# Edge loop of a graph attention layer: the sum of a batch moved one batch later, the queries behind the sums, bank registers loaded 16 at a time

**Trace summary.** The page is one execution under the profiler, slowest core; times in us unless marked ns, Lnnn a source line. Parts: engine busy times, 40 slices in busy tenths (PEclk is TensorE's granted clock), DMA queues, the critical chain, the costliest instruction groups (busy, mean ns, idle before and its releaser), DMA issues. The chain is left out here.

```text
span 1246.6 us, 22984 instructions
## 1 busy us (share of the span) xinstructions
PE 1004.6 (81%) x5857; PEld 736.2 (59%) x5857; DVE 777.0 (62%) x1479; ACT 461.3 (37%) x1146; POOL 606.8 (49%) x639
## 2 busy tenths in 40 slices
PE   3987857888888889898888888897898309999996
PEld 2766635555555556555555555564787307778885
DVE  4436336768778678787786786774444305777775
ACT  1222202434344334343343343434211105666563
POOL 4422356666576576676676765740222251322232
PEclk9897979989999899899998998997896559999998
DMA  6352576666676676666676766750425122444430
GB/s 217 118 111 109 187 250 198 183 190 204 175 208 187 191 207 179 195 204 184 193 208 178 211 177 191 206 144 1 134 79 180 55 80 72 110 119 123 131 78 2
DMA packets 90854, 192.35 MB, mean 154 GB/s; under 512 B 18100, under 2 KB 46393, under 8 KB 90750
## 3 DMA queue, kind: packets, MB, share of 16 engines
q0 software_dynamic: 41200, 120.02, 34.5%
q1 hardware_dynamic: 47268, 68.63, 17.4%
q10 hardware_dynamic: 2282, 2.37, 0.6%
HBM read 166.08 MB, written 28.66 MB: 156 GB/s over the span
## 5 line engine op out<-in xcount | busy, mean ns | idle before, releaser
L868 POOL DMA_INDIRECT kv<-kv_tab,index x440 | 453.5, 1031 | 228.3 <-issue 127.6
L1205 PE MATMUL ps_acc<-weighted,hot 128*128 128x264 f32 x880 | 311.4, 462 | 31.0 <-DVE weighted L1027 28.0
L943 ACT ACTIVATE accq<-ps_acc x441 | 171.5, 389 | 360.3 <-PE ps_acc L1205 295.7
L1153 PE MATMUL ps_q<-accq,hotT 128*128 x1320 | 192.5, 284 | 26.7 <-DVE run_b L1135 17.1
L1205 PEld LDWEIGHTS ps_acc<-weighted,hot 128*128 128x128 f32 x880 | 143.1, 204 | 83.2 <-issue 61.4
L1153 PEld LDWEIGHTS ps_q<-accq,hotT 128*128 128x128 bf16 x1320 | 126.2, 98 | 81.9 <-issue 38.2
L1091 DVE TENSOR_TENSOR prod<-kv,ps_q 128x1024 f32<-128x1024 f32 x110 | 133.6, 1215 | 46.3 <-PE ps_q L1153 36.1
L1027 DVE TENSOR_TENSOR weighted<-kv,probs 128x1024 f32<-128x1024 f32 x110 | 133.3, 1214 | 4.1 <-PE ps_acc L1205 4.1
L1099 DVE TENSOR_REDUCE scores<-prod 128x32 f32<-128x1024 f32 x110 | 133.2, 1211 | 2.9
L1618 POOL DMA_INDIRECT out_dram<-yb,token x32 | 51.1, 1596 | 169.5 <-DVE yb L1812 169.5
L1209 PEld LDWEIGHTS ps_acc<-ident 128*128 128x128 bf16 x440 | 45.0, 102 | 86.4 <-issue 63.1
(11 more groups left out here) (295 smaller groups left out, 1609.5 us busy)
## 6 DMA issues: line engine op xcount, KB each, us to landing
w_raw<-in_L_ffn_w_dram SPq DMA_DIRECT2D x16, 1024.0 KB, 5.4
rel_wide<-rel_rows SPq DMA_DIRECT2D x28, 512.0 KB, 4.5
kv<-kv_tab,index POOLq DMA_INDIRECT x440, 3.7
xnT_rows<-xnT_now SPq DMA_DIRECT2D x25, 256.0 KB, 2.3
kv_tab<-kv SPq DMA_DIRECT2D x25, 256.0 KB, 2.1
xT<-xnT_rows SPq DMA_DIRECT2D x25, 256.0 KB, 2.7
x_buf<-kv SPq DMA_DIRECT2D x8, 520.0 KB, 7.7
xb<-x_buf SPq DMA_DIRECT2D x8, 520.0 KB, 4.7
```

The costliest lines, as they stand in the source:

```text
L868: pool.indirect_dma_start(kv[:, BS * g % RING + m, :], None, kv_tab, bass.IndirectOffsetOnAxis(ap=index[:, g // BC % 2, column:column + 1] ...
L943: act.activation(t["acc"][:, tile, :], ps_acc[:, bank, 0:W], ACT.Copy).then_inc(flushed, 1)
L1153: last = pe.matmul(ps_q[:, m, :], hotT[:, g % BODY, m * P:(m + 1) * P], t["q3"][:, bass.ds((steps[m] >> 4) + part * D, D)], start=(part == ...
L1205: pe.matmul(ps_acc[:, bass.ds(bank, 1), 0:W], hot[:, g % 2, m * P:(m + 1) * P], weighted[:, g % 2, m, :], start=False, stop=True, skip_gro ...
```

**Old kernel.**

| | before |
|---|---|
| median of 3 runs | 1239.92 us (1236.62 to 1257.84) |
| the profiled execution | 1248.39 us, span 1246.6 us |
| TensorE matmul busy | 1004.6 us (81%) |
| VectorE busy | 777.0 us (62%) |
| GpSimd busy | 606.8 us (49%) |
| ScalarE busy | 461.3 us (37%) |
| granted TensorE clock, 250 to 750 us | 0.95 to 0.97 of full |

**Computes.**

```python
qkv = (x @ W_qkv + b_qkv).reshape(N, H, 3 * DH)      # N = 3125, H = 8, DH = 32
q, k, v = (qkv[..., :DH], qkv[..., DH:2 * DH], qkv[..., 2 * DH:])
scores = jnp.einsum('ehd,ehd->eh', k[src], q[dst]) * COEF
smax = jax.ops.segment_max(scores, dst, num_segments=N)
ex = jnp.exp(scores - smax[dst])
denom = jax.ops.segment_sum(ex, dst, num_segments=N)
probs = ex / jnp.maximum(denom[dst], 1e-20)
message = jax.ops.segment_sum(v[src] * probs[:, :, None], dst, num_segments=N)
out = jnp.concatenate([x, message.reshape(N, D)], axis=1) @ W_out + b_out
```

**Change tried.** Sums of a batch are made one batch later than its weighting (`SUM = LAG + 1`), so the loop has one batch more. The signal `summed` moves from the sum's matmul to the marking matmul behind it. ScalarE copies the four banks of a batch in a row, and copies the turned one-hots afterwards, not between them. TensorE's queries come after the columns that the softmax carries; registers are loaded 16 at a time every four batches, on TensorE between the sums and the queries, on ScalarE at the end of a batch. The rescaling of a bank moves with the sums to the last batch of a chunk.

```diff
+SUM = LAG + 1
...
-    BATCHES, TIMES = z.BATCHES, z.BATCHES + LAG
+    BATCHES, TIMES = z.BATCHES, z.BATCHES + SUM
...
-                    if first >= BODY and first % BODY == 0 or first == LAG:
-                        count = BS * min(BODY - first % BODY, TIMES - first)
-                        tables["tile"] = [None] * (BS * (first % BODY)) + load_table(
-                            act, f"old_tile{first}", t["done_tile"], at.batch(BS, -BS * LAG), count, 4 * NP - 1)
                     if ph == 1 and first > BC:
                         take_rise(at)
-                    for m in range(BS):
-                        if m == 2 and 0 <= g + 1 < BATCHES:
-                            take_hot(at.later(1), g + 1)
-                        if g >= 0:
-                            if g or m:
-                                act.wait_ge(summed, at.batch(BS, m - BS * LAG))
-                            tile = tables["tile"][first % BODY * BS + m]
-                            flush(at.batch(BS, m + 2 - BS * LAG), bass.ds(tile & 3, 1), bass.ds(tile >> 2, 1))
-                        if ph == 1 and first > BC and m == 1:
-                            take_exp(at)
+                    if first >= SUM:
+                        tiles = tables["tile"]
+                        for m in range(BS):
+                            if first > SUM or m:
+                                act.wait_ge(summed, at.batch(BS, m - BS * SUM))
+                            tile = tiles[(first - SUM) % BC * BS + m]
+                            flush(at.batch(BS, m + 2 - BS * SUM), bass.ds(tile & 3, 1), bass.ds(tile >> 2, 1))
                     if ph == 1 and first > BC:
+                        take_exp(at)
                         take_probs(at)
                         take_factor(at)
                     if 0 <= g + 1 < BATCHES:
+                        take_hot(at.later(1), g + 1)
                         take_sums(at.later(1), g + 1)
+                    if (first + 1 - SUM) % BC == 0 and first + 1 >= SUM and first + 1 < TIMES:
+                        count = BS * min(BC, TIMES - first - 1)
+                        tables["tile"] = load_table(act, f"old_tile{first}", t["done_tile"],
+                                                    at.batch(BS, BS - BS * SUM), count, 4 * NP - 1)
...
-                    if ph == 2 and g >= BC:
+                    if (first - SUM) % BC == 0 and first - SUM >= BC:
                         rescale(at, words)
...
                 def add_up(at, m, bank, fresh):
-                    g = at.first - LAG
-                    pe.matmul(ps_acc[:, bass.ds(bank, 1), 0:W], hot[:, g % 2, m * P:(m + 1) * P], weighted[:, g % 2, m, :],
-                              start=False, stop=True, skip_group_check=True).then_inc(summed, 1)
-
-                    pe.wait_ge(flushed, at.batch(BS, m + 2 - BS * LAG))
+                    pe.matmul(ps_acc[:, bass.ds(bank, 1), 0:W], hot[:, (at.first - SUM) % 2, m * P:(m + 1) * P],
+                              weighted[:, (at.first - SUM) % 2, m, :],
+                              start=False, stop=True, skip_group_check=True)
+                    pe.wait_ge(flushed, at.batch(BS, m + 2 - BS * SUM))
                     pe.matmul(ps_acc[:, bass.ds(fresh, 1), W:W + 2], t["ident16"][:, :], t["ident16"][:, 0:2],
-                              start=True, stop=True, skip_group_check=True)
+                              start=True, stop=True, skip_group_check=True).then_inc(summed, 1)
...
-                    if first % BODY == 0:
-                        count = BS * min(BODY, TIMES - first)
-                        tables["step"] = load_table(pe, f"step{first}", t["node_bank"], at.batch(BS, BS), count, highest)
...
-                    if g >= 0:
-                        pe.wait_ge(weighted_ready, at.batch(1, 1 - LAG))
-                        pe.wait_ge(hot_ready, at.batch(1, 1 - LAG))
-                        pe.wait_ge(sums_ready, at.batch(1, 1 - LAG))
-                        if ph == 2 and g >= BC:
+                    if first >= SUM:
+                        pe.wait_ge(weighted_ready, at.batch(1, 1 - SUM))
+                        pe.wait_ge(hot_ready, at.batch(1, 1 - SUM))
+                        pe.wait_ge(sums_ready, at.batch(1, 1 - SUM))
+                        if (first - SUM) % BC == 0 and first - SUM >= BC:
                             pe.wait_ge(scaled, at.chunk(1, -1))
...
+                    if ph == BC - 1 and first + 1 < TIMES:
+                        load_steps(first + 1)
+                    if softmax:
+                        carry_columns(at)
                     if ph == 1 and first > BC:
                         turn_back(at)
                         spread_rise(at)
                     if first + 1 < BATCHES:
                         expand(at.later(1), steps)
-                    if softmax:
-                        carry_columns(at)
```

More of the change, by code:

```diff
@@ L169, in gps_layer @@
             t["hselT"] = sb("hselT", [z.H, P])
-            t["node_bank"] = sb("node_bank", [1, z.SPAD + BS * (LAG + 1)], I32)
+            t["node_bank"] = sb("node_bank", [1, z.SPAD + BS * (SUM + 1)], I32)
             t["done_tile"] = sb("done_tile", [1, z.SPAD], I32)
@@ L610, in register_rows @@
                     dve.tensor_scalar(row0_at[:, :], row0[:, :], -1.0, None, ALU.add).then_inc(scale_rows, 1)
-                    behind = t["node_bank"][:, BS * (LAG + 1):BS * (LAG + 1) + z.STEPS]
+                    behind = t["node_bank"][:, BS * (SUM + 1):BS * (SUM + 1) + z.STEPS]
                     c.add(dve.tensor_reduce(words[:, :], packed[:, :, :], AX.X, ALU.add))
@@ L774, in edge_stage @@
     COEF = 1.0 / DH ** 0.5
-    BATCHES, TIMES = z.BATCHES, z.BATCHES + LAG
+    BATCHES, TIMES = z.BATCHES, z.BATCHES + SUM
     BC = CH // BS
-    LAPS = BATCHES // BODY - 3
-    assert BC == 4 and BODY == 2 * BC and LAG == 6 and LAPS > 0
+    assert BC == 4 and BODY == 2 * BC and LAG == 6
     with ExitStack() as st:
@@ L964, in body @@
                         mixes[first]()
-                    if first == LAG:
+                    if first == SUM:
                         act.wait_ge(banks_clear, 1)
-                    if first >= BODY and first % BODY == 0 or first == LAG:
-                        count = BS * min(BODY - first % BODY, TIMES - first)
-                        tables["tile"] = [None] * (BS * (first % BODY)) + load_table(
-                            act, f"old_tile{first}", t["done_tile"], at.batch(BS, -BS * LAG), count, 4 * NP - 1)
                     if ph == 1 and first > BC:
                         take_rise(at)
-                    for m in range(BS):
-                        if m == 2 and 0 <= g + 1 < BATCHES:
-                            take_hot(at.later(1), g + 1)
-                        if g >= 0:
-                            if g or m:
-                                act.wait_ge(summed, at.batch(BS, m - BS * LAG))
-                            tile = tables["tile"][first % BODY * BS + m]
-                            flush(at.batch(BS, m + 2 - BS * LAG), bass.ds(tile & 3, 1), bass.ds(tile >> 2, 1))
-                        if ph == 1 and first > BC and m == 1:
-                            take_exp(at)
+                    if first >= SUM:
[5 more added lines that the diff above has]
+                            flush(at.batch(BS, m + 2 - BS * SUM), bass.ds(tile & 3, 1), bass.ds(tile >> 2, 1))
                     if ph == 1 and first > BC:
+                        take_exp(at)
                         take_probs(at)
@@ L1010, in rescale @@
                     chunk = at.first // BC - 1
-                    if at.i is not None:
-                        bank = (words[(chunk - 1) % 2] >> (at.i * 2 + (chunk - 1) // 2 * 2)) & 3
-                    elif chunk <= 2 * PACK:
+                    if chunk <= 2 * PACK:
                         bank = (words[(chunk - 1) % 2] >> ((chunk - 1) // 2 * 2)) & 3
@@ L1017, in rescale @@
                     dve.wait_ge(factor_ready, at.chunk())
-                    dve.wait_ge(summed, at.batch(BS, -BS * LAG))
+                    dve.wait_ge(summed, at.batch(BS, -BS * SUM))
                     acc = ps_acc[:, bass.ds(bank, 1), 0:W].rearrange("p a (h c) -> p (a h) c", h=H)
@@ L1105, in body @@
                     chunk, g = first // BC, first - LAG
-                    if ph == 2 and g >= BC:
+                    if (first - SUM) % BC == 0 and first - SUM >= BC:
                         rescale(at, words)
-                    if g >= 0:
+                    if 0 <= g < BATCHES:
                         weight(at, g)
-                    if ph == 0 and first:
+                    softmax = ph == 0 and 0 < chunk <= CJ
+                    if softmax:
                         sweep(at)
@@ L1268, in _, with load_steps @@
                 mixes = (mix_gk, mix_vk, mix_fc, mix_q, clear_banks)
+                def load_steps(first):
+                    tables["next"] = load_table(pe, f"step{first}", t["node_bank"], BS * (first + 1),
```

(25 more changed lines are left out.)

**Outcome.** New time over old: 0.9578, so faster.

The changed kernel takes 1187.24 us (median of 4 runs, 1182.62 to 1197.93) against 1239.77 us for the kernel before in the same series: a ratio of 0.9578, 95% interval 0.9504 to 0.9651, so 52.5 us less. The forecast was 1180 us.

What follows compares the result with a forecast made beforehand. It took the edge stage, with TensorE its longest chain, as the bound: 5.5 us per two chunks times 13.5 is 74 us, less about 3 us of sums and some for gathers and VectorE, so 60 us off: 1180 us, 1150 to 1215.

Steps and rivals of the forecast that it cites:

- Waits for the weighting, 28.0 us expected.: Edge stage, TensorE: summing a batch later takes away its waits for the weighting, 2.1 us each time, 28.0 us in all.
- Waits for ScalarE's copies, 17.9 us expected.: Marking matmul on TensorE: copying one-hots after the four banks removes most of its waits, 1.3 us each time, 17.9 in all.
- Two short loads stop TensorE as long as one long one.: TensorE's table load: two loads of half the size cost the same 3 us as the one of 3.03 us.
- Shorter stops should keep the clock: I count the 2.1 us as gained: Sums after TensorE's load: shorter stops avoid half-clock matmul pairs, 1.23 us instead of 0.71, gaining 2.1 us per two chunks.
- A floor lies near: Edge chunks: GpSimd's gathers need 21.1 of 24.5 us, so at most 92 us comes off, some gain lost waiting for them.
- VectorE's chain takes some.: Edge loop: VectorE's own chain, sweep and shift, takes some of the gain; no separate size given.
- The extra batch, 3 us: Edge loop: the one batch more adds about 3 us of sums.
- The feared other side: Edge loop: 27 stops each lower the clock, copies delay marks; 28 us plus a third per step, about 1250; slower: 0.03.

**Why the prediction was right, and where its steps were not.**

The forecast of 60 us less (1180 us, range 1150 to 1215) met a measured 52.5 us less (1187.24 us against 1239.77). The main cause is that TensorE, whose work and stops set the pace of the edge loop, lost its waits within a batch, and did not pay for that in clock. In the loop's 27 chunks its idle time fell from 102.6 to 70.7 us and its busy time from 558.7 to 523.9 us, at a mean clock of 0.95 in both. Without the new loads the rest of the change gave a ratio to the kernel before of 0.9819 (1221.92 us), the new loads alone gave 0.9855 (1228.71 us), and the whole 0.9578. That is 18 and 15 thousandths against 42. Each is known to some 6 or 7 thousandths, so the ratios alone do not show that the two are worth more together than their sum; the 27 chunks of the profiled runs, 32.3 and 16.7 us shorter against 66.7, point that way.

In the chunks the 66.7 us are put together as follows, in the terms of the prediction: waits for the weighting 24 us, waits for ScalarE's copies 19 us that the trace shows as idle and some 19 that it does not, the clock 9 us, less 11 us of new waits for the exponential. This makes 60 us; 7 us stay unassigned. The prediction had 28 us for the weighting, 18 for the copies and 28 for the clock, and took off 11 us for the gathers and VectorE's chain. That its sum came out near is luck in part: the term for the copies was some 20 us too small and the term for the clock 19 us too large, and the 11 us taken off, mainly for the gathers, were lost in waits for the exponential instead.

**Waits for the weighting, 28.0 us expected.** Right. In the chunks this wait fell from 25.5 to 1.9 us, and all idle time ahead of the sums from 31.0 to 9.1 us. It takes the sums' extra batch of slack: with only ScalarE's order changed this wait stayed at 29.6 us in the chunks and the time at 1221.79 us.

**Waits for ScalarE's copies, 17.9 us expected.** The mechanism was right and the term too small. The idle time ahead of the marks fell from 24.4 to 1.2 us, and beside it the four sums of a plain batch became about 0.17 us shorter without a row that shows it as idle, as matmuls' ends are modelled (2.99 to 2.71 us with what was idle). Over 110 batches that is some 19 us, an estimate. Changing ScalarE's order alone gave 22 us (1221.79 us against 1243.75, ratio 0.9812).

**Two short loads stop TensorE as long as one long one.** Right: 14 stops of 41.2 us in all, then 27 stops of 40.9 us in all.

**"Shorter stops should keep the clock: I count the 2.1 us as gained", some 28 us.** This is the step that failed. The shorter stops kept the clock only half of the time: before the change each of 13 stops of 3.0 us was followed by a fall of TensorE's clock, after it 13 of 26 stops of some 1.7 us. The mean granted clock over the chunks reads 0.95 before and after; the time at the low one of its two levels fell from 72 to 54 us, which at half rate is a gain of 9 us and not 28.

By themselves the new loads came nearer to the step. In the kernel before, only 5 of 26 stops lowered the clock, the low level took 27 us instead of 72 (a gain of 22 us in the chunks), and the time was 1228.71 us. As the waits were taken away with the old loads in place the clock became worse: 72 us at the low level, 96 with ScalarE's order changed, 116 with all but the loads changed (1221.92 us). Against that last kernel the new loads save half of 116 - 54, or 31 us. So they did not gain 28 us over the kernel before; they saved the other parts from losing about as much.

The place of the load has a part in it. With the short loads of TensorE ahead of the scores' transpose instead of behind the sums, the low level took 92 us and the time was 1205.84 us, with less idle time on TensorE than the change has (68.4 against 70.7 us). The length had none that can be seen at the new place: with one load of 32 registers there, stops of 3.2 us, the low level took 64 us and the time was 1190.22 us, a ratio of 0.9576 against 0.9578 with two short loads. At the old place the long loads were worse than the short ones (1221.92 us and 0.9819 against 1205.84 us and 0.9707), but there ScalarE's loads differed too, so length is not excluded. Nor is a better clock in the chunks always worth time: with ScalarE's order changed and no batch of slack, the new loads brought the low level from 96 to 65 us and the chunks from 641.9 to 628.2 us, and the time stayed (1221.79 and 1222.75 us). Why a stop ahead of the queries costs less clock than one ahead of the transpose was not isolated.

The clock's two levels, 1.2 and 2.4 GHz, are seen in the sum pairs of the kernel before: 0.71 us at a granted clock of 1.00 and 1.23 us after a stop, at 0.52. The two stretches, first at full clock, then behind the stop (length, busy us of TensorE, weight load, VectorE, ScalarE, GpSimd, then the granted clock):

```profile
507.00:510.00 3.00, 2.96 (x18) 1.82 (x17) 2.56 (x3) 1.27 (x3) 2.18 (x3) 1.00 0.73 216
```

```profile
515.00:519.00 4.00, 3.73 (x14) 2.51 (x15) 2.50 (x8) 0.97 (x3) 2.81 (x3) 0.52 0.70 212
```

The Trainium skill, "TensorE: Matmul & The Clock Gate", section "HAM oscillation — how this bites in real kernels", describes gaps in TensorE's work after which it starts at half rate, and puts the cost at half of the throttled time. The trace agrees in kind, as slow matmuls follow many of the stops, and in size: the chunks with 116 us at the low level had 34.9 us more busy time than those of the change with 54 us, with the same number of matmuls, where half of the difference, an estimate by that page, is 31 us.

**"A floor lies near": because of the gathers at most 92 us can come off, and some gain is lost in waits for them.** The bound was not reached, and a loss to the gathers was not found. GpSimd's gathers and their issue fill 21.8 us ((465.4 + 132.9) x 16 / 440) of the 22.0 us of a chunk, which looks like a limit. Without half of the gathers the changed kernel took 1184.67 us and its 27 chunks 598.8 us instead of 594.6; VectorE's waits for rows (19.9 us) turned into longer waits for the transpose (45.4 to 64.1 us). TensorE's own work and stops are the limit. By the ratios (0.9502 against 0.9578, intervals overlapping) up to some 9 us for the gathers are not excluded.

**VectorE's chain takes some.** Right in a small way: TensorE now waits 11.6 us for the exponential that follows VectorE's shift, against 0.5 before. **The extra batch, 3 us:** 2.3 us.

**What was not in the sum.** Behind the edge stage the profiled run of the change is 7.6 us longer (378.6 against 371.0 us) with the same 1777 matmuls, 7.7 us more of them busy, at a granted clock of 0.83 instead of 0.86. A part of the gain is given back there by the clock. What lowers it there is open; the kernel before with the new loads alone has the same (378.4 us at 0.84).

**The feared other side** was that each of the 27 short stops would lower the clock as the 14 long ones did, and that marks would wait for copies now released by the marks. The first came at 13 of 26 stops; the second did not come, as the idle time ahead of the marks is 1.2 us. The 1250 us given for it does not follow from its own prices either: a third of a microsecond at each of 440 steps is some 145 us alone.

**What to carry to other kernels.**

When an engine that sets the pace waits for several others within one step, give it a step of slack, and keep an unrelated long instruction (here a 0.60 us copy on ScalarE) out of the middle of a series of steps in which two engines wait for each other by turns; look at the length of the whole step, since waits can hide in modelled matmul times. After taking waits away read TensorE's granted clock again: an unavoidable stop may cost more than before, and moving it can be worth more than shortening it. Read the whole launch as well, since a better clock in one stretch can be lost in another. A queue that is busy nearly all the time is a suspect for the bound, not a proof; halve its work before building on it.

**What the runs showed of the hardware that was not expected.**

Loading 32 registers stopped TensorE for about 3 us, 16 registers for 1.5 us (41.2 / 14 and 40.9 / 27), at either place.

A stop of 3.0 us ahead of the transpose was followed by a fall of TensorE's clock each time (13 of 13), one of some 1.7 us ahead of the queries in 5 of 26 cases with TensorE idle 103.8 us of the chunks, and in 13 of 26 with it idle 70.7 us. With loads of 16 registers and TensorE idle about 70 us of the chunks in both, the low level took 92 us with TensorE's load ahead of the transpose and 54 us with it behind the sums: the clock did not follow the amount of idle time.
